# Causal attention: raw scores six units ahead of a block's first score in place of three

## What was changed

The raw scores run up to six units (`LEAD`) ahead of a block's first score in place of three, with two ahead of block 0's successor and three ahead of the next as before. Two helpers say how many raw scores are done before a block and by each of its units. The turns of the shift for the next block, which stood in the last two units of a block, follow the unit `known`, at which that block's raw scores are complete, by two and three units; the turns of the queries two blocks ahead stand three and two units before `known`. The stacking of those queries on GpSimd and the projection of the input chunks move earlier to fit.

```diff
--- before.py
+++ after.py
@@ -795,7 +795,7 @@
             chain.ready()
 
 
-LEAD = 3
+LEAD = 6
 BLOCKS = [(0, qb) for qb in range(CHUNKS)] + [(1, qb) for qb in reversed(range(CHUNKS))]
 
 
@@ -831,18 +831,33 @@
     return b * CHUNKS + c
 
 
+def raws_before(n):
+
+    ahead = (2, 3) + (LEAD,) * (len(BLOCKS) - 2)
+    return before_block(n + 1) + (min(ahead[n], len(units_of(n + 1))) if n + 1 < len(BLOCKS) else 0)
+
+
+def raws_by(n, u):
+
+    if n + 1 == len(BLOCKS):
+        return raws_before(n)
+    U = len(units_of(n))
+    return raws_before(n) + (u + 1) * (raws_before(n + 1) - raws_before(n)) // U
+
+
 def causal_jobs():
 
     last = len(BLOCKS)
     size = [len(units_of(n)) for n in range(last)]
     jobs = [[[] for _ in range(size[n])] for n in range(last)]
-    chunks_in = {1: (4,), 2: (5,), 3: (6, 7), 4: (8, 9), 5: (10, 11, 12), 6: (13, 14, 15)}
+    chunks_in = {1: (4,), 2: (5,), 3: (6, 7), 4: (8, 9, 10), 5: (11, 12, 13), 6: (14, 15)}
     jobs[0][0] += [("query", 2, 0), ("rows", 3)]
     jobs[0][1] += [("query", 2, 1), ("project", 3), ("rope", 3)]
     jobs[0][2] += [("split", 4)]
     jobs[0][3] += [("keys", 3), ("stack", 3)]
     for n in range(last):
         U = size[n]
+        known = next((u for u in range(U) if raws_by(n, u) >= before_block(n + 2)), U - 1) if n + 2 <= last else 0
         if n:
             for t, kind in ((1, "out"), (2, "y"), (3, "wo"), (3, "square")):
                 jobs[n][t].append((kind, n - 1))
@@ -858,13 +873,15 @@
             jobs[n][project] += [("project", p), ("rope", p)]
             jobs[n][keys].append(("keys", p))
         if n and n + 2 < last:
-            if n > 1:
-                jobs[n][max(0, U - 11)].append(("stack", n + 2))
-            jobs[n][U - 6].append(("query", n + 2, 0))
-            jobs[n][U - 5].append(("query", n + 2, 1))
+            if 1 < n < 7:
+                jobs[n][9 if n == 6 else 0].append(("stack", n + 2))
+            elif n > 1:
+                jobs[n - 1][size[n - 1] - 4].append(("stack", n + 2))
+            jobs[n][max(0, known - 3)].append(("query", n + 2, 0))
+            jobs[n][max(0, known - 2)].append(("query", n + 2, 1))
         if n + 1 < last:
-            jobs[n][U - 2].append(("shift", n + 1, 0))
-            jobs[n][U - 1].append(("shift", n + 1, 1))
+            jobs[n][min(U - 1, known + 2)].append(("shift", n + 1, 0))
+            jobs[n][min(U - 1, known + 3)].append(("shift", n + 1, 1))
     return jobs
 
 
@@ -878,16 +895,14 @@
                         ("project", 1), ("split", 2), ("keys", 0), ("query", 0, 0), ("query", 0, 1)]),
             (None, raw[:ahead], [("rope", 1), ("keys", 1), ("stack", 1), ("rows", 2),
                                  ("query", 1, 0), ("query", 1, 1), ("project", 2)]),
-            (None, raw[ahead:ahead + 2], [("rope", 2), ("shift", 0, 0), ("shift", 0, 1), ("keys", 2), ("stack", 2),
-                                          ("split", 3)])]
-    done = ahead + 2
+            (None, raw[ahead:raws_before(0)], [("rope", 2), ("shift", 0, 0), ("shift", 0, 1), ("keys", 2), ("stack", 2),
+                                               ("split", 3)])]
+    done = raws_before(0)
     for n in range(last):
-        U, following = len(units_of(n)), len(units_of(n + 1)) if n + 1 < last else 0
-        for u in range(U):
-            target = before_block(n + 1) + (u + 1) * following // U + min(LEAD, U - 2)
-            target = max(done, min(target, len(raw)))
-            plan.append(((n, u), raw[done:target], jobs[n][u]))
-            done = target
+        for u in range(len(units_of(n))):
+            plan.append(((n, u), raw[done:raws_by(n, u)], jobs[n][u]))
+            done = raws_by(n, u)
+    assert done == len(raw)
     plan.append((None, [], [("out", last - 1), ("sums", last - 2), ("y", last - 1), ("wo", last - 1), ("square", last - 1),
                             ("sums", last - 1)]))
     return plan
```

## What the kernel has to compute

```python
Bx, Tx, Cx = x.shape                       # 2, 4096, 64
h = _rmsnorm(x, ln1_w)
q = (h @ wq.T).reshape(Bx, Tx, NH, HD).transpose(0, 2, 1, 3)     # NH 4, HD 16
k = (h @ wk.T).reshape(Bx, Tx, NKV, HD).transpose(0, 2, 1, 3)    # NKV 2
v = (h @ wv.T).reshape(Bx, Tx, NKV, HD).transpose(0, 2, 1, 3)
...
scores = jnp.einsum('bhtd,bhsd->bhts', q, k) / jnp.sqrt(jnp.float32(HD))
causal = jnp.tril(jnp.ones((Tx, Tx), dtype=bool))
scores = jnp.where(causal[None, None], scores, jnp.float32(-1e+30))
att = jax.nn.softmax(scores, axis=-1)
y = jnp.einsum('bhts,bhsd->bhtd', att, v).transpose(0, 2, 1, 3).reshape(Bx, Tx, Cx)
x = x + y @ wo.T
```

## The kernel as it stood

| | us |
|---|---|
| median of 3 runs (2413.41 to 2418.64) | 2416.78 |
| the profiled execution's own time | 2415.14 |
| span of the profiled execution | 2413.3 |
| TensorE matmul busy | 2101.9 (87%) |
| VectorE busy | 1575.1 (65%) |
| ScalarE busy | 1431.9 (59%) |
| GpSimd busy | 671.2 (28%) |
| VectorE, maxima of raw scores, x576 | 630.6, 1.133 each |
| ScalarE, exponentials, x1152 | 590.2, 0.560 each |
| TensorE, scores L1133, x1152 | 425.3, then 60.9 idle before them |
| TensorE, raw scores L1116, x1152 | 383.5, then 18.1 idle before them |

### One profiled run, no edit

The page is one execution under the profiler, slowest core; times in us unless marked ns, Lnnn a source line. Parts: engine busy times, 40 slices in busy tenths (PEclk is TensorE's granted clock), DMA queues, the critical chain, the costliest instruction groups (busy, mean ns, idle before and its releaser), DMA issues. The chain is left out here.

```text
span 2413.3 us, 35797 instructions
## 1 busy us (share of the span) xinstructions
PE 2101.9 (87%) x11140; PEld 1224.4 (51%) x11140; DVE 1575.1 (65%) x1969; ACT 1431.9 (59%) x2131; POOL 671.2 (28%) x880
## 2 busy tenths in 40 slices
PE   6489999978999994689999999999999886569998
PEld 2368888856888883333333332323323333545555
DVE  4667777766777775477777768675666543736565
ACT  4367777756777772356666666676776773124343
POOL 3222423432242341412224210000000101146676
PEclk9579999978999996699999999999999997579999
DMA  3000000000000000000000000000000001068896
GB/s 80 0 1 0 0 0 0 0 0 0 0 0 0 0 0 11 1 1 1 1 1 1 1 1 1 1 1 1 1 1 1 1 1 34 1 160 166 171 172 114
DMA packets 41708, 55.90 MB, mean 23 GB/s; under 512 B 16768, under 2 KB 18176, under 8 KB 41600
## 3 DMA queue, kind: packets, MB, share of 16 engines
q1 hardware_dynamic: 40880, 54.35, 11.0%
q10 hardware_dynamic: 720, 0.13, 0.0%
HBM read 52.10 MB, written 2.36 MB: 23 GB/s over the span
## 5 line engine op out<-in xcount | busy, mean ns | idle before, releaser
L1323 DVE TENSOR_REDUCE ca.peaks<-ca.pM 128x2 f32<-128x1024 f32 (+3 forms) x576 | 630.6, 1133 | 308.0 <-PE ca.pM L1116 174.2
L1229 ACT ACTIVATE ca.probs<-ca.pS 128x512 f32<-128x512 f32 (+3 forms) x1152 | 590.2, 560 | 240.2 <-PE ca.pS L1133 193.6
L1133 PE MATMUL ca.pS<-ca.QT,ca.KT 99*128 99x512 bf16 (+3 forms) x1152 | 425.3, 374 | 60.9 <-ACT ca.probs L1229 41.0
L1116 PE MATMUL ca.pM<-ca.KT,ca.QT 96*128 96x512 bf16 (+3 forms) x1152 | 383.5, 374 | 18.1 <-DVE ca.peaks L1323 15.4
L573 ACT ACTIVATE ga.attn<-ga.pS 128x1024 f32<-128x1024 f32 x256 | 263.5, 1029 | 160.1 <-PE ga.pS L498 143.3
L722 DVE TENSOR_TENSOR ga.attn_lo<-ga.attn,ga.attn_hi 128x1024 fp32r<-128x1024 f32 x256 | 313.9, 1226 | 35.5
L1133 PEld LDWEIGHTS ca.pS<-ca.QT,ca.KT 99*128 99x128 bf16 x1152 | 111.1, 98 | 376.1 <-ACT ca.probs L1229 324.2
L1150 PE MATMUL ca.pO<-ca.probs,ca.VA 128*32 128x512 f32 (+3 forms) x2304 | 291.5, 579 | 0.0
L575 ACT ACTIVATE ga.attn<-ga.attn 128x1024 f32<-128x1024 f32 x256 | 271.6, 1061 | 30.1
L718 DVE CAST ga.attn_hi<-ga.attn 128x1024 fp32r<-128x1024 f32 x256 | 180.0, 703 | 164.7 <-ACT ga.attn L575 164.6
L1276 POOL TENSOR_TENSOR ca.squares<-all.XC 128x256 f32<-128x256 f32 x16 | 9.8, 612 | 798.7 <-DVE all.XC L1361 798.7
(11 more groups left out here) (247 smaller groups left out, 3040.4 us busy)
## 6 DMA issues: line engine op xcount, KB each, us to landing
ex.wb<-wd SPq DMA_DIRECT2D x96, 160.0 KB
ex.wb<-wd SPq DMA_DIRECT2D x48, 256.0 KB
ex.wb<-wd SPq DMA_DIRECT2D x32, 224.0 KB
ex.wb<-wd SPq DMA_DIRECT2D x80, 64.0 KB
tok.x<-x SPq DMA_DIRECT2D x16, 256.0 KB, 8.3
out<-all.H SPq DMA_DIRECT2D x16, 128.0 KB, 5.7
ro.raw<-w SPq DMA_DIRECT2D x4, 340.0 KB, 5.8
ex.wb<-wd SPq DMA_DIRECT2D x32, 28.0 KB
```

The source lines that it names most:

```text
L1116: last = pe.matmul(pM[:, h, 0:keys], QT[0:STACK, n % 3, h, t * P:(t + 1) * P], KT[0:STACK, b, h // 2, c * CH:c * CH + keys], start=True, s ...
L1133: last = pe.matmul(pS[:, h % 2, q0:CH], KT[:, b, h // 2, (c * CT + t) * P:(c * CT + t + 1) * P], QT[:, n % 3, h, q0:CH], start=True, stop= ...
L1229: act.activation(probs[:, e % 2, hh, q0:CH], pS[:, hh % 2, q0:CH], ACT.Exp, scale=float(HD) ** -0.5).then_inc(probs_made, 1)
L1323: dve.tensor_reduce(peaks[:, t, 2 * k:2 * k + 2, c:c + 1].rearrange("p h c -> p (h c)"), pM[:, 2 * k:2 * k + 2, 0:keys], AX.X, ALU.max).th ...
```

## Timing with the edit

Slower: a run takes 0.87% more time than it did.

The changed kernel took 2434.86 us (median of 4 runs, 2432.81 to 2437.30) beside 2415.10 us of the kernel before (2410.52 to 2418.64): a ratio of 1.0087, 95% interval 1.0069 to 1.0105. It is slower by about 20 us, where 10 us faster was forecast. Measured a second time it took 2429.64 us, a ratio of 1.0069 (1.0042 to 1.0097).

A forecast was written before the change was run, and what follows sets the result against it. TensorE was taken to set the pace in the causal stage, so only its waits could be won. The terms, -13.5 - 3 + 3 + 3 + 1, gave about -10, some 2406 us, 8 times in 10 between 2398 and 2414.

The forecast's parts named there:

- the price of a moved copy: In wide units, ScalarE's 1.02 us copy exceeds 0.78 us free by 0.24 us; about 28 copies, at most 7, taken as 3 us.
- 13.5 us won: At block starts, waits for ScalarE's copy of the shift, 15.5 us at 14 of 15 starts, lose about 13.5 us.
- three more raw units early on: In block 1, three more raw units at 2.36 us of VectorE each cost 7 us at most, taken as 3 us.
- 1 us for the turns of block 0: In block 0's last unit, which gets both shift turns, a cost of about 1 us.
- TensorE to save their share at the end: At the end, TensorE saves its share of block 1's three extra raw units; counted within their 3 us cost.
- the waits of raw scores for maxima: Of 15.4 us that raw scores wait for maxima, 3 us go as the shift's VectorE chain leaves the short diagonal units.
- a way to 2435 us: VectorE holds early growing blocks, +7, and moved copies stall TensorE fully, +28, outweighing 16.5 us won; slower at all: 0.09.

## Afterwards

### Why the prediction was wrong

The forecast was 2406 us, 10 us faster; the kernel became 20 us slower (2434.86 for 2415.10 us, a ratio of 1.0087; 1.0069 when measured again).

**The step that failed first: the price of a moved copy.** The forecast counted 13.5 us won for some fourteen stops of 1.1 us, in which a block's first score waits for ScalarE's copy of the shift. It charged each moved copy 0.24 us, by which its 1.02 us exceed the 0.78 us that ScalarE is idle in a full unit, and 3 us in all. The stops did go, but the idle time was not free for a copy. In a unit with a copy ScalarE first waits 0.84 us for TensorE's turn, then copies for 1.02 us, and only then starts the exponentials that TensorE waits for: such a unit takes 4.05 us in place of 2.94, so that a copy costs 1.1 us and not 0.24. In block 10, which ran at full clock in both kernels, the two units that got a copy became 2.2 us longer and the last two units, which lost theirs, 2.7 us shorter: the block went from 75.93 to 75.54 us. The kernel before had shown the price: its full units with a copy of queries took 4.06 us. At full clock all through, blocks 7 to 15 took 555.6 us with a lead of three and zero-weight matmuls in the stops, and 553.8 us with a lead of six and turns moved apart: 1.9 us for eight stops. As a whole, too, the lead of six gained nothing: with the turns moved apart and TensorE kept busy in the stops of the first two blocks, it stood at 0.9995 of the kernel before (0.9976 to 1.0014), while the lead of three with matmuls in its stops at block starts stood at 0.9969 (0.9951 to 0.9987).

**The term that was mis-sized: three more raw units early on, taken as 3 us, and 1 us for the turns of block 0.** The forecast put all three into block 1; the plan puts one into block 0 and two into block 1. These two blocks took 15.4 us more (88.90 for 73.47 us; 17 us more in a second trace). With both put back, the kernel fell from a ratio of 1.0087 to 1.0032. With only the raw scores of the first blocks moved in the kernel before, the same two blocks took 17.5 and 15.2 us more in two traces; with only the turns moved, 5.2 us more in one. A raw unit on top costs wherever the lead grows: at full clock 1.6 to 1.9 us each in block 7, when they were put there, since VectorE then takes the maxima of three units in 7.13 us without a break and TensorE waits for it. The forecast expected TensorE to save their share at the end. It did not: with the turns apart, blocks 13 and 14 took 65.27 us with six raw units beside 66.06 us with nine, 0.8 us for three units. In block 1 TensorE also stood up to 2.5 us at a time, and its mean granted clock fell from 0.93 to 0.75. With only the stops filled by matmuls of zero weight, the clock was 0.97 and block 1 took 50.48 in place of 56.57 us, so the clock is about half of what block 1 lost. Nor did the waits of raw scores for maxima shrink by the 3 us forecast: they grew from 15.4 to 24.7 us.

**What was not foreseen: turns that share a unit.** All turns go through one PSUM bank. The new units of query and shift turns were often those of another turn, and TensorE stood for the copy or VectorE's work between the two. Thirteen turns moved by a few units brought the kernel from 1.0087 to 1.0025 (1.0004 to 1.0045). Block 14 alone, where the shift turns had landed behind two turns of the output, took 28 to 34 us in seven traces with the turns there, and 25.26 us with them apart.

**A gain that was not foreseen either.** In the trace of the kernel before, blocks 8, 9, 11 and 15 began with a spell at 1.2 GHz after the stop at their start, and took 271.91 us; without those stops they took 260.89 us. So the stops cost more through the clock than by their length, and this part of the change did pay, about 10 us in the late blocks of two pairs of traces. None of nine traces with a lead of six in the late blocks shows such a spell in blocks 7 to 12. Matmuls of zero weights in those stops, without moving any turn, gave as much: 261.48 us for the same four blocks, and 2404.52 us, a ratio of 0.9969, for the kernel.

The main cause, outright: the longer lead put three raw units into the first two blocks, and turns into units of the growing blocks and of block 14 that already had one; there TensorE stood and dropped to 1.2 GHz. That cost 15 to 17 us in blocks 0 to 2, 6 in blocks 3 to 6 and 2.5 to 5 in block 14, against about 10 us of clock saved in the late blocks. The two remedies overlap and their parts do not add up exactly: the first blocks put back gave 0.0055 of the ratio, the turns moved apart 0.0062, together more than 0.0087. The forecast had named a way to 2435 us: early blocks held by VectorE, and each moved copy stalling TensorE for its whole length. Both happened in part, but that the number was met is luck. The full price of the copies was paid back where they had stood, the early blocks lost twice what was put on them there, and the turns that share a unit and the clock were not in that sum.

Open: the raw units of blocks 0 to 2 alone, with the turns as before, cost 10 to 12 us there in two traces and nothing at the end (ratios 1.0003 and 0.9999), as later blocks of these traces kept their clock better. Why is not settled. Whether moving an input chunk from block 6 to block 4 costs anything is not settled either (ratio 1.0054, 1.0034 to 1.0074, with it put back).

### What to carry to other kernels

An engine's idle time inside a period is room for more work only if the engine waits for nothing that the period needs. Here ScalarE's 0.78 us were a wait for TensorE, which waits for ScalarE in turn, and a copy in the unit cost its whole length. Look for a period of the same loop that already carries such a piece of work, and read the price there; look also at what else passes the same buffer in that unit. Running ahead shifts work from blocks where it is hidden to blocks where it is not; price it at both ends. And before moving anything because TensorE stops for a microsecond, try filling the stop with harmless matmuls: here that gave 0.3%, and the move lost 0.7 to 0.9%.

### What the runs showed of the hardware

- A stop of 1.1 us of an otherwise busy TensorE can be followed by a spell at 1.2 GHz that costs more than the stop: block 10 took 75.93 us in one trace and 78.75 us, at a mean clock of 0.96, in another of the same program. With the stops filled, no block from 2 on had such a spell.
- Which stops have that effect changes from run to run. In one series of 25 runs the kernel before took from 2401.69 us, at a mean granted clock of 0.931, to 2424.80 us at 0.921. The Trainium skill, TensorE: Matmul & The Clock Gate, section "What's actually happening", says that the switch is not tied to the kernel's start and that the count of slow matmuls changes from run to run; the two traces of the kernel before agree, with different blocks slowed in each.
- Matmuls of zero weights, added to sums that are open anyway, count as work for the clock: 1.00 in place of 0.93 in block 1 of the kernel before, and 42.08 us in place of 43.70 with 16 more matmuls in that block and 16 in the one before it.
